# Clearing pages, first scatters and weight loads moved in an attention kernel with sorted leaf networks

## The diff under test

Thirty pages are cleared ahead of the first unit, right after the node weights are loaded. After that, page n + 30 is cleared in place n, eight in each unit, and all eight are issued after the unit's eight stack loads; before, one or two came after each head's load, two of them in units 0 to 3. The eight scatters of the last batch for the first net are issued by GpSimd at the end of the first stage, behind the last page table, and GpSimd itself waits for the last clears. The second net's weights are loaded with tiles 6 to 25, where they were loaded with tiles 0 to 19, and split from tile 29 on, where it was 24.

```diff
+FIRST_CLEARS = 30
...
+        self.s_scattered = ctx.enter_context(nc.semaphore("last_batch_scattered0"))
...
         def clears_after(n):
 
-            fast = 2 * STEPS // QT * 2
-            if n < 0:
-                return []
-            ks = (2 * n, 2 * n + 1) if n < fast else (n + fast,)
-            return [k for k in ks if k < NETS * N_TILES]
+            return [n + FIRST_CLEARS] if 0 <= n < NETS * N_TILES - FIRST_CLEARS else []
...
                     sp.dma_start(x_in[:], x_tiles(x, 0)).then_inc(s_x, 16)
                     load_nodes()
+                    for k in range(FIRST_CLEARS):
+                        clear(k // NETS, k % NETS, cleared_for(k))
...
                 for h in range(GH):
                     if 0 <= u + 1 < 2 * B:
                         load_stack(b, g, h)
-                    for k in clears_after(QT * u + h):
+                for n in range(QT * u, QT * u + QT):
+                    for k in clears_after(n):
                         clear(k // NETS, k % NETS, cleared_for(k))
...
             wait_alone(sp, s_store, 16 * B)
-            sp.wait_ge(s_clear[B - 1], 16 * (pages_by(B - 1) - pages_by(B - 2)))
...
             for k in range(PAGE_MORE):
                 new_pages(last, k)
+            pool.wait_ge(s_slot, B)
+            pool.wait_ge(s_clear[last], 16 * (pages_by(last) - pages_by(last - 1)))
+            for t in range(QT):
+                keep.scatter(pool, last, 0, t, keep.s_scattered)
...
+FIRST = 6
...
-        s_scat = [sem(f"last_batch_scattered{n}") for n in range(NETS)]
+        s_scat = [keep.s_scattered] + [sem(f"last_batch_scattered{n}") for n in range(1, NETS)]
...
-            if j < TRANSFERS:
-                return "weights", 1, j
+            if FIRST <= j < FIRST + TRANSFERS:
+                return "weights", 1, j - FIRST
...
-            n, k = (1, j - 24) if j < N_TILES else (2, j - N_TILES - 28)
+            n, k = (1, j - 29) if j < N_TILES else (2, j - N_TILES - 28)
...
-            for n in range(NETS):
+            for n in range(1, NETS):
                 for t in range(QT):
                     keep.scatter(pool, B - 1, n, t, s_scat[n])
```

## The computation

```python
x = L0_attn_x                                   # (8, 1024, 256) float32
# 1: windowed attention, 16 heads of 16, then layer norm
q, k, v = (split_heads(x @ W) for W in (Wq, Wk, Wv))
scores = einsum("bhqd,bhkd->bhqk", q, k) / sqrt(16)
scores = exp(scores - max(scores, axis=-1))     # the maximum is over all 1024 keys
scores = where(mask, scores, 0.0)               # window: -32 <= j - i <= 31
x = layernorm(x + (softmax(scores) @ v) @ Wo)
# 2: three fast-feedforward networks (q, k, v): a tree of depth 4 picks one of 16 leaves for each row
def fff(x):                                     # 256 -> 64 -> 256 in the chosen leaf
    leaf = descend(x, node_w, node_b)
    return relu(x @ w1[leaf] + b1[leaf]) @ w2[leaf] + b2[leaf]
q, k, v = fff_q(x), fff_k(x), fff_v(x)
x = layernorm(x + softmax(q @ k.T / 16) @ v)
```

## The kernel as it stood

| | before |
|---|---|
| median of 3 runs | 2202.26 us (2193.43 to 2205.07) |
| profiled execution, its own time | 2202.43 us |
| its span | 2200.7 us |
| TensorE matmul busy (PE) | 1955.7 us, 89% |
| VectorE busy (DVE) | 1599.3 us, 73% |
| ScalarE busy (ACT) | 1351.9 us, 61% |
| GpSimd busy (POOL) | 951.3 us, 43% |
| mean granted TensorE clock | 0.953 |

### Profiler output for the unedited kernel

How to read it: one execution, slowest core, us unless ns; L and a number is a source line. 1 busy time by engine, 2 the same in 40 slices (tenths; PEclk the granted TensorE clock), 3 DMA queues, 4 the chain that set the end, 5 groups by cost and what they waited for, 6 DMA issues and landing times. The chain is left out here.

```text
span 2200.7 us, 44841 instructions
## 1 busy us (share of the span) xinstructions
PE 1955.7 (89%) x14352; PEld 1554.8 (71%) x14352; DVE 1599.3 (73%) x4188; ACT 1351.9 (61%) x2511; POOL 951.3 (43%) x1472
## 2 busy tenths in 40 slices
PE   3979889999999999999999984687889689999997
PEld 2546567667667667677676663576878579999997
DVE  2667677787786986977977845497979367777775
ACT  1768667777777787787787732475767234444442
POOL 4313423555554565565556555300020655555511
PEclk9999999999999999999999965799999889999999
DMA  2684685767658656857765534979877333333311
GB/s 60 107 156 84 153 162 100 154 126 143 135 112 170 130 117 144 153 119 154 142 117 113 108 84 133 314 233 280 271 263 235 114 90 97 97 94 96 95 40 40
DMA packets 207298, 304.55 MB, mean 138 GB/s; under 512 B 48429, under 2 KB 108890, under 8 KB 207066
## 3 DMA queue, kind: packets, MB, share of 16 engines
q1 hardware_dynamic: 157322, 195.73, 42.8%
q0 software_dynamic: 29440, 68.98, 10.8%
q10 hardware_dynamic: 20304, 36.97, 4.5%
HBM read 104.16 MB, written 115.87 MB: 100 GB/s over the span
## 5 line engine op out<-in xcount | busy, mean ns | idle before, releaser
L1449 DVE CUSTOM_DVE_ANT_0 above<-p_half,above 128x512 f32<-128x512 f32 x1024 | 684.5, 683 | 195.0 <-ACT above L1151 140.9
L1151 ACT ACTIVATE above<-p_diff 128x512 f32<-128x512 f32 x1024 | 603.3, 605 | 215.4 <-PE p_diff L1032 185.5
L1032 PE MATMUL p_diff<-d_stack,q_stack 96*128 96x512 bf16 x1024 | 397.0, 390 | 19.1 <-DMA d_stack<-d_parts 13.9
L1036 PE MATMUL p_half<-k_stack,q_stack 96*128 96x512 bf16 x1024 | 391.3, 385 | 13.4 <-DVE row_max L1449 11.4
L1755 POOL DMA_INDIRECT raw<-sorted_y,slot x192 | 206.1, 1073 | 351.5 <-DMA sorted_y<-y_tile 296.4
L1081 PEld LDWEIGHTS p_pv<-v_win,w_win 128*128 128x128 f32 x2048 | 302.9, 197 | 46.6 <-ACT w_win L1176 6.5
L1081 PE MATMUL p_pv<-v_win,w_win 128*128 128x34 f32 x2048 | 290.4, 267 | 2.7 <-ACT w_win L1176 2.7
L205 POOL DMA_INDIRECT sorted_x<-y,slot x192 | 199.5, 1039 | 89.8 <-issue 50.3
L2002 ACT ACTIVATE pt_hi<-p_one 128x512 fp32r<-128x512 f32 x128 | 69.5, 595 | 246.3 <-PE p_one L1878 246.3
L1032 PEld LDWEIGHTS p_diff<-d_stack,q_stack 96*128 96x128 bf16 x1024 | 139.9, 138 | 74.2 <-issue 33.4
L1170 ACT ACTIVATE w_win<-p_win 128x512 f32<-128x512 f32 x256 | 154.2, 602 | 51.8 <-PE p_win L1057 46.9
(11 more groups left out here) (277 smaller groups left out, 5013.9 us busy)
## 6 DMA issues: line engine op xcount, KB each, us to landing
sorted_x<-zeros SPq DMA_DIRECT2D x141, 256.0 KB, 3.4
x_tile<-sorted_x SPq DMA_DIRECT2D x141, 256.0 KB, 4.2
sorted_y<-y_tile ACTq DMA_DIRECT2D x141, 256.0 KB, 3.8
q_stack<-q_parts SPq DMA_DIRECT2D x256, 96.0 KB, 3.6
k_stack<-k_parts SPq DMA_DIRECT2D x256, 96.0 KB, 4.1
d_stack<-d_parts SPq DMA_DIRECT2D x256, 48.0 KB, 3.5
v_win<-v_tiles POOLq DMA_DIRECT2D x16, 544.0 KB, 5.6
v_win<-v_tiles POOLq DMA_DIRECT2D x32, 272.0 KB, 6.8
```

The source lines that it names most:

```text
L1032: nc.tensor.matmul(p_diff[s % 2][:], qs, d_stack[0:SPLIT_ROWS, h, :], start=True, stop=True).then_inc(s_diff, 1)
L1036: nc.tensor.matmul(p_half[s % 3][:], qs, k_stack[0:SPLIT_ROWS, h, HALO + S // 2:HALO + S], start=True, stop=True).then_inc(s_half, 1)
L1151: nc.scalar.activation(above[:, s % 4], p_diff[s % 2][:], ACT.Relu).then_inc(s_above, 1)
L1449: nc.vector.tensor_tensor_reduce(out=above[:, s % 4], in0=p_half[s % 3][:], in1=above[:, s % 4], scale=1.0, scalar=-3.0e38, op0=ALU.add, o ...
```

## Timing with the edit

New time over old: 0.9848, so faster.

| | before | after |
|---|---|---|
| median | 2201.81 us (2193.43 to 2205.07, 4 runs) | 2167.53 us (2156.55 to 2175.26, 4 runs) |
| ratio | | 0.9848, 95% interval 0.9823 to 0.9874 |
| profiled execution, its own time | 2202.43 us | 2156.55 us |
| its span | 2200.7 us | 2154.8 us |
| TensorE matmul busy | 1955.7 us | 1932.9 us |

The change makes the kernel 34.3 us faster by the medians, 1.5%.

A forecast was written before the change was run, and what follows sets the result against it. TensorE was taken to bound the stage where most of the change acts, with stalls in the first units. Waits -17, clock -3, clears ahead +2 and tile load -1 gave 19 us less: 2183 us, range 2171 to 2198.

The forecast's parts named there:

- The main cause: First splits of units 1 to 4: clears between stack loads on SyncE's queue stall ScalarE and TensorE, 13.74 us in unit 1.
- the floor: First splits of units 1 to 4: waits keep about unit 0's 4.3 us, falling to about 4, 4, 3, 2; 17 us less.
- The clock: TensorE in the first units, granted clocks 0.89, 0.77 and 0.74 around the stalls: recovered clock gives an estimated 3 us more.
- Thirty clears ahead: Before unit 0's stack loads at 43.7 us: 7.9 MB of clears take 39 us, ending near 52 us; 2 us charged.
- The boundary: End of first stage: some 8 us later on GpSimd, about balances; tile 2's 6.62 us load shrinks, 1 us gained.

## Review

### Why the prediction had the direction and missed the size

**The main cause, right.** Before, SyncE issued two clears of a page behind every head's stack loads in units 0 to 3, and the loads of the following heads stood behind them in its program. ScalarE's first split of the next queries in a unit needs all eight stacks of that unit, and TensorE, in order, stood with it. The prediction read that from the waits at the first splits of units 1 to 4. With the same number of clears issued behind the eight heads' loads, and nothing else changed, the kernel took 2165.1 us, a ratio of 0.9847 where the whole change had 0.9848. In the changed kernel the loads of unit 1 were issued in 38.1 us instead of 50.8, and the first split came 12.7 us earlier.

On this the Trainium skill has, in "DMA: Bandwidth & Descriptors", section "Issuing engines are not separate DMA queues", that initiating DMAs on several engines at once saves only the sequencer's time to initiate them, "which is usually small relative to the DMA itself". For one clear the trace of before agrees: 0.5 us to issue and 3.2 us from there to landing, medians of the clears up to 450 us. In a row of transfers the issues add up all the same: the landings overlap, the issues follow one another, and 48 loads and 14 clears took 50.8 us until the last was issued. No run here issued from a second engine.

**The step that failed: the floor.** The prediction held that the four waits of 13.7, 8.2, 5.7 and 2.8 us would fall to about 4, 4, 3 and 2, because unit 0, with no clears before it, still waited 4.3 us: 17 us gained. They fell to 1.6, 1.3, 0 and 0: 27.5 us gained. Unit 0's wait was no floor for the others. Its loads ran from 43.7 to 83.8 us, and its split stood ready at 81.7 (86.0 less the wait). One pair of them took 4.95 us to issue, where the pair ahead of it took 1.23:

```profile
75.26 1.23 SPq L588 DMA_DIRECT2D q_stack<-q_parts  x2
76.53 4.95 SPq L588 DMA_DIRECT2D k_stack<-k_parts  x2
```

Without these 3.7 us more, by an estimate from the two rows, 0.6 us of the wait would have been left. The changed kernel has such a row in unit 0 too, 5.33 us at 77.5, and waited 4.9 us there. In both, GpSimd issued three loads of 1.1 MB in all at about that time (75.2 to 77.6 us before, 74.1 to 76.4 after); that they are the reason is not shown. In unit 1 of the changed kernel no row of the loads was longer than 2.4 us, and the end was set elsewhere: SyncE had issued the loads of seven heads by 141.7 us, waited 2.0 us until the unit at work was done with the last head's stack, and issued the last head's loads by 147.9 us; the split was ready at 149.5 us and ran at 151.1, 3.2 us behind the last issue. In units 3 and 4 it found its stacks loaded. The trace of before had smaller waits as well: 0.4 to 3.0 us at the first splits of units 5 to 14, behind one clear for each head. The floor had to be worked out from such rows, and not taken from the one unit without clears.

**The clock, too small.** 3 us were put down for it. At the first split of unit 4 the changed kernel is 34.2 us ahead; 0.6 us of this it had at unit 0 and the waits explain 27.5 us, so some 6 us are left. In the four stretches of 20 us that held the first three stalls and the work behind them the granted clock had been 0.89, 0.77, 0.74 and 0.83, a mean between the two levels of 1.2 and 2.4 GHz. In the first of these stalls TensorE stopped at 152 us, and the clock was at the lower level from 156 to 168 us, while TensorE worked again from 165 us on. In the changed kernel all stretches from 100 to 420 us show 1.00. TensorE's busy time in windows of 2 us behind the three stalls, each times the share of the clock that was missing, adds up to an estimated 8 us, so the clock can account for the 6 us. That it does is argued, not shown.

**Thirty clears ahead, charged 2 us: nothing.** They were issued from 15.5 to 34.2 us, in 18.7 us where the prediction had reckoned 39, so they were done before the first stack loads at 42.6 us, and the first split of unit 0 came 0.6 us earlier than before. They also gained nothing: with the thirty ahead and one clear still behind each head's loads the kernel had a ratio of 0.9899, and without the thirty, all clears behind the loads, 0.9847.

**The boundary, 1 us gained: wrong, though too small to decide.** The prediction had the scatters leave the path of the first tile, the first stage end 8 us later and the weight splits done just in time for TensorE's first layer, and gained 1 us in the tiles. The first stage ended not 8 us later behind the last slots (VectorE's cast of the last batch's slot numbers, which the scatters need) but 13: the eight scatters of GpSimd took 10 us, and it left the block 7.2 us after the last of them. So the weight splits, which the chain of waits now runs through, put the first layer 33.4 us behind the last slots, where it was 27.9. That the tiles gave some of it back is not shown: from the first layer to the first exponential of the attention the changed kernel took 327.2 us and the kernel before 330.6, but the kernel with the clears alone changed also took 327.2. From the last slots to that exponential the two kernels with the new boundary took 360.5 and 361.3 us, the four with the old one 354.9 to 358.5. The times cannot tell so small a loss: with scatters and weights changed alone the kernel took 2199.9 us, a ratio of 1.0008 with an interval of 0.9987 to 1.0030.

**The range.** It ended at 2171 us, and the sum of 19 us was carried by one guess, the floor. With it at nothing the same sum gives 32 us, about 2170 us; the clock at 6 us instead of 3 makes it 35 us, where 34.3 were measured. A range that let both terms go so far would have held the time. That this sum comes so near is in part luck: with the sizes read from the traces, 27.5 us of waits, 6 of the clock, nothing for the clears and some 4 lost at the boundary, it is about 30 us, and the interval of the ratio runs from 28 to 39 us.

### What to carry to other kernels

Transfers that nobody waits for do not belong between those that an engine waits for, when one sequencer issues both: put the urgent ones first in the program and the others in one block behind them, where even 16 in a row cost nothing here. Look for it where an issuing engine's rows follow each other without a pause while its last transfer ends a wait. To forecast what is left of such a wait, add up the rows of the urgent transfers alone, look for what else the last of them has to wait for, such as its buffer coming free, and compare with the time at which the waiting engine is ready; a wait seen in one other place may have a reason of its own. Work moved ahead of a stage's end to take it off the next stage's start delays that start for every engine, if the stages are separated by a barrier.

### What the runs showed of the hardware that was not expected

The same last units of the first stage took 178 to 179 us or 189 to 192 us, and, as far as one profile of each kernel can tell, not by the change: from the first split of unit 14 to the last slots the profiled executions show 189.3 us before, 178.7 us after, 178.2 us with the clears alone, 192.1 us with the boundary alone, 191.0 us with one clear between the loads, and 190.9 us with the clears behind the loads, although the time of the last kernel equals that of the changed one. What differs is when the granted clock falls: in the 10 us that begin 80 us after that split it is 1.00 in the two kernels with the short stretch and 0.67 to 0.76 in the four others. Windows of 10 us of before, which at this point is 36 us later than after:

```profile
1244.00:1254.00 10.00, 9.95 (x86) 7.58 (x86) 8.36 (x25) 7.72 (x16) 7.79 (x11) 1.00 0.23 76
...
1260.00:1270.00 10.00, 10.00 (x66) 6.75 (x66) 6.87 (x21) 7.87 (x15) 1.06 (x3) 0.75 0.00 1
1270.00:1280.00 10.00, 9.69 (x59) 7.34 (x58) 5.76 (x20) 4.94 (x9) 7.03 (x10) 0.76 0.21 69
```

And of after:

```profile
1214.00:1224.00 10.00, 9.95 (x86) 7.78 (x84) 7.12 (x22) 7.10 (x14) 5.06 (x6) 1.00 0.24 80
1224.00:1234.00 10.00, 9.82 (x79) 7.04 (x78) 8.63 (x29) 9.24 (x17) 4.52 (x8) 1.00 0.09 29
1234.00:1244.00 10.00, 8.34 (x71) 6.29 (x71) 7.03 (x27) 4.80 (x8) 5.70 (x10) 0.99 0.39 126
1244.00:1254.00 10.00, 9.29 (x61) 7.68 (x60) 3.19 (x8) 2.62 (x4) 6.72 (x20) 0.50 0.08 23
```

Before, the clock fell while TensorE was still busy for 10.00 of 10 us, and 66 matmuls were done there where 79 were done after. What made it fall then, and not some 20 us later, no run here shows. Whoever compared the two profiles alone would have put some 10 us of this to the change.
